# Splitting the decoder-weight load and moving setup work in a fused modulated feed-forward kernel

## What was changed

The decoder weights are loaded in two transfers, rows 0 to 7 in the place of the old one and the rest behind fc. Units 0 and 4 use rows 0 to 7 alone; unit 4 moves from step 0 to step -1, where it writes a hidden bank that the first group's hidden product waits for. The scale of fc is made after hidden chunk 0 instead of chunk 3 (VectorE: 2), that of the projection ahead of the first hidden maximum instead of behind it. ScalarE copies the combined weight a second time, into the convolution's buffer, and GpSimd instead of VectorE subtracts to make the low parts. The offset product is made in two halves, one ahead of the spread of the hidden scale and one behind it.

```diff
...
         ld_bias = sem("ld_bias")
         ld_w = {n: sem("ld_" + n) for n in raw}
         ld_conv = sem("ld_conv")
-        ld_units = sem("ld_units")
+        ld_units = [sem(f"ld_units{n}") for n in range(2)]
         ld_dec = sem("ld_dec")
         ld_ln = sem("ld_ln")
         ld_xt = [sem(f"ld_xt{n}") for n in range(2)]
...
             if not isinstance(n, int) or n > 0:
                 eng.wait_ge(s, n)
 
-        UNIT_ORDER = (0, 1, 2, 4, 5, 6, 7, 3)
+        UNIT_ORDER = (0, 4, 1, 2, 5, 6, 7, 3)
 
         def unit_bank(unit):
 
...
             sp.dma_start(modw_s[:, :, :], mod_w).then_inc(ld_mod, 16)
             sp.dma_start(xt_in[:, 0, :, :], x_t[:, :, 0:GT]).then_inc(ld_xt[0], 16)
             sp.dma_start(raw["w1"], w1_t.rearrange("p a b -> p (a b)")).then_inc(ld_w["w1"], 16)
-            sp.dma_start(decw_s, dec_w).then_inc(ld_units, 16)
+            sp.dma_start(decw_s[:, 0:8, :], dec_w[:, 0:8, :]).then_inc(ld_units[0], 16)
             sp.dma_start(raw["w2"], w2_t.rearrange("p a b -> p (a b)")).then_inc(ld_w["w2"], 16)
             sp.dma_start(xt_in[:, 1, :, :], x_t[:, :, GT:2 * GT]).then_inc(ld_xt[1], 16)
             sp.dma_start(convw_s[:, :, :], conv_w).then_inc(ld_conv, 16)
             sp.dma_start(convb_s[:, :], conv_b).then_inc(ld_conv, 16)
             sp.dma_start(raw["fc"], fc_t.rearrange("p a b -> p (a b)")).then_inc(ld_w["fc"], 16)
+            sp.dma_start(decw_s[:, 8:RANK, :], dec_w[:, 8:RANK, :]).then_inc(ld_units[1], 16)
             sp.dma_start(decb_s[:, :, :], dec_b).then_inc(ld_dec, 16)
             sp.dma_start(declw_s, dec_last_w).then_inc(ld_dec, 16)
             sp.dma_start(declb_s, dec_last_b.to_broadcast([P, P])).then_inc(ld_dec, 16)
...
                                         decb_s[:, k, :].unsqueeze(1).broadcast_to([P, BATCHES, RANK]), ALU.add)\
                   .then_inc(u_biased, 1)
 
+            def combined_low():
+
+                pool.wait_ge(sel_ready, 4)
+                for m in range(2):
+                    cols = slice(m * GT, (m + 1) * GT)
+                    pool.wait_ge(g_high, 2 * m + 2)
+                    for q in (1, 3):
+                        rows = slice(q * KP, q * KP + KP)
+                        if m or q > 1:
+                            pool.wait_ge(g_step, 2 * m + q // 2)
+                        nc.gpsimd.tensor_tensor(g_parts[rows, cols], cv[rows, m, :], g_parts[rows, cols].bitcast(F32),
+                                                ALU.subtract).then_inc(g_step, 1)
+
             def centred_proj():
 
                 pool.wait_ge(l1_tables, 2)
...
                     decoder_bias(0)
                     decoder_bias(1)
                 if isinstance(j, int) and s == 1:
+                    combined_low()
+                    pool.wait_ge(g_step, 4)
                     centred_proj()
                 if d is not None:
                     keep_x1(d)
...
 
                 act.wait_ge(h_psum, HC * n + c + 1)
                 wait_past(act, silu_done, HC * n + c - 3)
+                if isinstance(n, int) and n == 2 and c < 2:
+                    act.wait_ge(g_step, 4)
                 act.wait_ge(ld_conv, 32)
                 nc.scalar.activation(cv[:, c % 4, :], hbank[c % 4][:, :], ACT.Identity, bias=convb_s[:, c:c + 1],
                                      scale=convw_s[:, c, 1:2]).then_inc(tap1_done, 1)
...
                     act.wait_ge(g_ready, m + 1)
                     nc.scalar.activation(g_parts[:, m * GT:(m + 1) * GT], pbank[m][:, :], ACT.Copy)\
                       .then_inc(g_high, 1)
+                    act.wait_ge(silu_done, HC + 5 + m)
+                    nc.scalar.activation(cv[:, m, :], pbank[m][:, :], ACT.Copy).then_inc(g_high, 1)
 
             def take_x1t(g):
 
...
                         silu(num(b), c)
                 if setup == 0:
                     take_unit(1)
+                    weight_sum(3, "proj")
                     take_unit(2)
-                    weight_sum(3, "proj")
                     weight_sum(1, "w2")
-                    take_unit(4)
                     take_unit(5)
                 if setup == -1:
                     round_weight(0, "w1")
                     take_unit(0)
+                    take_unit(4)
                 if d is not None and setup != FINAL:
                     take_x1t(d)
                 if setup == 1:
...
                                         u_last_parts[64:128, :].bitcast(F32), ALU.subtract)\
                   .then_inc(u_last_step, 1)
 
-            def combined_weight():
-
-                for m in range(2):
-                    cols = slice(m * GT, (m + 1) * GT)
-                    dve.wait_ge(g_high, m + 1)
-                    for q in (1, 3):
-                        rows = slice(q * KP, q * KP + KP)
-                        nc.vector.tensor_tensor(g_parts[rows, cols], pbank[m][rows, :],
-                                                g_parts[rows, cols].bitcast(F32), ALU.subtract)\
-                          .then_inc(g_step, 1)
-
             def offset_table():
 
                 dve.wait_ge(offset_ready, 1)
...
                 for c in range(HC):
                     if b is not None:
                         conv(b, [c])
-                    if setup == 0 and c == 2:
+                    if setup == 0 and c == 0:
                         weight_scale(2)
                     if c in (1, 3) and a is not None:
                         demodulate(a, c // 2)
...
                     split_z(d)
                 if e is not None:
                     ln_tile(e, 0)
+                if setup == 0:
+                    weight_scale(3)
                 if b is not None:
                     hidden_max(b, 0)
-                if setup == 0:
-                    weight_scale(3)
-                if setup == 1:
-                    combined_weight()
                 if b is not None and d is not None and setup != FINAL:
                     split_z(d)
                 if e is not None:
...
                     pe.wait_ge(wsum_ready, {0: 1, 3: 2, 1: 3}[n])
                 pe.wait_ge(consts_ready, 9)
                 if n:
-                    pe.wait_ge(u_taken, {2: 1, 3: 2, 1: 3}[n])
+                    pe.wait_ge(u_taken, {2: 1, 3: 3, 1: 4}[n])
                 nc.tensor.matmul(total_at(n), ones[:, :], wsum[:, n:n + 1], start=True, stop=True)\
                   .then_inc(wtotal_ready, 1)
 
...
 
                 k, r = divmod(unit, KP // 8)
                 r *= 8
-                pe.wait_ge(ld_units, 16)
+                pe.wait_ge(ld_units[1 if r else 0], 16)
                 if unit == 0:
                     pe.wait_ge(wscale_step, 1)
-                elif unit >= 4:
+                elif unit == 4:
+                    pe.wait_ge(y_scaled, 2)
+                elif unit > 4:
                     pe.wait_ge(conv_done, unit + 1)
                 elif unit >= 2:
-                    pe.wait_ge(u_taken, unit - 1)
+                    pe.wait_ge(u_taken, 1 if unit == 2 else 3)
                     pe.wait_ge(wscale_step, 5 if unit == 2 else 9)
                 for q in range(min(8, RANK - r)):
                     mm = nc.tensor.matmul(unit_bank(unit)[:, q * BATCHES:(q + 1) * BATCHES],
...
                                           stop=(c == HC - 1))
                 mm.then_inc(lnsum_ready, 1)
 
-            def offset_product():
+            def offset_product(chunks):
 
                 pe.wait_ge(u_taken, UNITS)
                 pe.wait_ge(proj_quant, 3)
-                for c in range(HC):
+                for c in chunks:
                     mm = nc.tensor.matmul(pbank[1][:, 0:C], lnb_s[:, c:c + 1].broadcast_to([P, P]),
                                           raw["proj"][:, c * C:(c + 1) * C], start=(c == 0), stop=(c == HC - 1))
-                mm.then_inc(offset_ready, 1)
+                if HC - 1 in chunks:
+                    mm.then_inc(offset_ready, 1)
 
             def first_modulated():
 
...
                     pe.wait_ge(xq_lo_ready, 2 * n + 2)
                     if isinstance(n, int) and n == 0:
                         pe.wait_ge(w1_quant, 1)
-                if isinstance(n, int) and n == 1 and c < 4:
-                    pe.wait_ge(u_taken, c + 4)
+                if isinstance(n, int) and n < 2 and c < 4:
+                    pe.wait_ge(u_taken, 2 if n == 0 else c + 4)
                 if c >= 4:
                     pe.wait_ge(conv_done, HC * n + c - 3)
                 else:
...
                         first_modulated()
                     if setup == 0 and c == 6:
                         decoder_unit(1)
-                    if setup == 0 and c == 3:
+                    if setup == 0 and c == 0:
                         weight_total(2)
                     if c in (3, 5) and a is not None and setup != -1:
                         modulated(a, c // 2 - 1)
...
                 if d is not None:
                     transpose_x1(d)
                 if setup == 0:
```

(7 more changed lines are left out.)

## The computation

```python
def _L0_ffn_ref(x, w1, conv_w, conv_b, w2):
    h = bit_linear(x, w1)             # act_quant(x) times weight_quant(w1)
    h = depthwise_conv1d(h.transpose(0, 2, 1), conv_w, conv_b)
    h = h.transpose(0, 2, 1)
    h = jax.nn.silu(h)
    return bit_linear(h, w2)

def _L1_cond_ref(x, mu, W_dec, b_dec, V):
    U = (mu @ W_dec + b_dec).reshape(B, IN_DIM + 1, K)      # K = 30
    param = jnp.einsum('bik,kj->bij', U, V)
    weight = param[:, :-1, :]
    bias = param[:, -1, :]
    return jnp.einsum('bsd,bde->bse', x, weight) + bias[:, None, :]

def _L1_ffn_ref(x, W_fc, ln_w, ln_b, W_proj):
    h = jnp.einsum('btd,hd->bth', x, absmean(W_fc))         # ternary, by the mean of |W|
    h = jax.nn.gelu(h, approximate=False)
    h = layernorm(h, ln_w, ln_b)
    return jnp.einsum('bth,dh->btd', h, absmean(W_proj))

x = x + _L0_ffn_ref(_L0_cond_ref(x, cond_512, ...), w1, conv_w, conv_b, w2)     # x: 64 x 64 x 256
x = x + _L1_ffn_ref(_L1_cond_ref(x, cond_512, W_dec, b_dec, V), W_fc, ln_w, ln_b, W_proj)
```

## Where the time went without the edit

| what | value |
|---|---|
| median of 3 runs | 392.49 us (391.8 to 393.72) |
| the profiled execution's own time, its span | 392.56 us, 390.8 us |
| TensorE busy | 353.3 us, 90% |
| VectorE busy | 309.3 us, 79% |
| ScalarE busy | 278.2 us, 71% |
| GpSimd busy | 172.1 us, 44% |
| TensorE busy in the stretches 10 to 20, 20 to 30 and 30 to 40 us | 6.19, 8.59, 10.00 us |
| granted clock in these | 0.91, 0.50, 0.91 |
| TensorE busy in 50 to 60, 60 to 70 and 70 to 80 us | 5.47, 8.62, 10.00 us |
| granted clock in these | 0.79, 0.70, 1.00 |

### One profiled run, no edit

How to read it: one execution, slowest core, us unless ns; L and a number is a source line. 1 busy time by engine, 2 the same in 40 slices (tenths; PEclk the granted TensorE clock), 3 DMA queues, 4 the chain that set the end, 5 groups by cost and what they waited for, 6 DMA issues and landing times. The chain is left out here.

```text
span 390.8 us, 6257 instructions
## 1 busy us (share of the span) xinstructions
PE 353.3 (90%) x1922; PEld 296.4 (76%) x1922; DVE 309.3 (79%) x604; ACT 278.2 (71%) x385; POOL 172.1 (44%) x186
## 2 busy tenths in 40 slices
PE   3689967997799899999999899989998999998995
PEld 2478956876467788877888788878887888787885
DVE  2887898799869987898879897989798885884442
ACT  1726993895799669975997679957995789682810
POOL 3031749420759306940496039711951196113131
PEclk9958986999789999999999999999999999999999
DMA  8992029100000003000210012000100010010011
GB/s 262 411 393 76 0 84 337 65 2 0 1 3 1 2 0 108 2 0 3 69 39 0 0 43 65 0 0 0 56 0 2 0 55 2 0 55 0 2 54 54
DMA packets 13415, 21.91 MB, mean 56 GB/s; under 512 B 1744, under 2 KB 10576, under 8 KB 12752
## 3 DMA queue, kind: packets, MB, share of 16 engines
q1 hardware_dynamic: 12816, 21.42, 15.4%
q10 hardware_dynamic: 576, 0.20, 0.4%
HBM read 17.42 MB, written 4.19 MB: 55 GB/s over the span
## 5 line engine op out<-in xcount | busy, mean ns | idle before, releaser
L1397 PE MATMUL pbank<-wst,gelu 128*128 128x258 f32 x512 | 124.1, 385 | 0.1
L1397 PEld LDWEIGHTS pbank<-wst,gelu 128*128 128x128 f32 x512 | 93.1, 190 | 11.8 <-issue 0.2
L431 POOL TENSOR_TENSOR rstd<-ln_stat,minus_half 128x1 f32<-128x1 f32 x32 | 17.9, 561 | 138.0 <-DVE ln_stat L989 138.0
L548 ACT ACTIVATE hid<-cv 128x512 f32<-128x512 f32 x64 | 71.1, 1167 | 0.9 <-DVE cv L896 0.2
L888 DVE SCALAR_TENSOR_TENSOR cv<-hbank,convw_s,cv 128x504 f32<-128x504 f32 x64 | 47.2, 740 | 18.5 <-ACT cv L541 18.0
L541 ACT ACTIVATE cv<-hbank,convb_s,convw_s 128x512 f32<-128x512 f32 x64 | 48.9, 777 | 12.6 <-PE hbank L1277 9.8
L622 ACT ACTIVATE hq<-hq_int 128x1024 bf16<-128x1024 int8 x32 | 36.2, 1133 | 23.4 <-DVE hq_int L935 23.4
L1277 PE MATMUL hbank<-xq_hi,w1q 128*128 128x512 f32 x128 | 44.7, 432 | 2.6 <-DVE xq_lo L880 2.2
L452 POOL TENSOR_TENSOR square_sum<-square_sum,square 128x512 f32<-128x512 f32 x36 | 46.1, 1280 | 1.8
L896 DVE SCALAR_TENSOR_TENSOR cv<-hbank,convw_s,cv 128x504 f32<-128x504 f32 x64 | 46.8, 734 | 0.0
L1277 PE MATMUL hbank<-xq_lo,w1q 128*128 128x512 f32 x128 | 42.8, 417 | 0.0
(11 more groups left out here) (160 smaller groups left out, 593.1 us busy)
## 6 DMA issues: line engine op xcount, KB each, us to landing
xt_in<-in_x_t SPq DMA_DIRECT2D x8, 512.0 KB, 5.5
xs<-in_x SPq DMA_DIRECT2D x8, 512.0 KB, 8.0
xs<-in_dec_w SPq DMA_DIRECT2D x1, 3840.0 KB, 16.5
out<-xs SPq DMA_DIRECT2D x7, 512.0 KB, 3.1
hid<-in_w_t SPq DMA_DIRECT2D x1, 1024.0 KB, 8.0
gelu<-in_w_t SPq DMA_DIRECT2D x1, 1024.0 KB, 18.5
gelu<-in_fc_t SPq DMA_DIRECT2D x1, 1024.0 KB, 19.9
gelu<-in_proj_t SPq DMA_DIRECT2D x1, 1024.0 KB, 12.0
```

Of the source, the lines that this page charges most:

```text
L548: nc.scalar.activation(hid[:, :, c], cv[:, c % 4, :], ACT.Silu).then_inc(silu_done, 1)
L1397: nc.tensor.matmul(pj[:, 0:C + 2], gelu[:, p, c, t * P:(t + 1) * P], wst[:, c, :], start=(c == 0), stop=(c == HC - 1))
```

## A guess before measuring

The setup's single waits between TensorE, VectorE and ScalarE were taken to shift the end, TensorE being busiest afterwards. Offset product 2.3 + decoder 0.5 + low parts 0 = 2.8 us from 392.5, so 389.7 us, 8 in 10 between 387.6 and 391.9.

## Timing with the edit

The edit cost 0.81% of the run time.

| | before | with the change |
|---|---|---|
| median of 20 runs each | 393.50 us (391.06 to 395.49) | 396.12 us (394.95 to 399.40) |
| ratio to before | 1 | 1.0081, 95% interval 1.0063 to 1.0100 |
| profiled execution, its span | 392.56 us, 390.8 us | 398.72 us, 396.9 us |
| VectorE instructions in the page | 604 | 600 |

The kernel is slower by 0.8%, some 3 us. The profiled execution of the changed kernel took 2.6 us more than the median of its 20, so the difference of the spans is larger than the loss.

A forecast was written before the change was run, and what follows sets the result against it.

The forecast's parts named there:

- The low parts leave VectorE: 0 us.: Setup, low parts: 2.86 us leave VectorE, which waited 0.56 us for z anyway, so it only idles more: 0 us.
- Half of the offset product fits into the idle time: 2.3 us.: Setup, around the hidden scale's spread: 2.7 us of product fits almost into TensorE's idle time; spread slips 0.4, next group gains 2.3 us.
- The first decoder units follow without a pause: 0.5 us.: Setup: both first units follow the first modulated product without a pause; the first hidden product may start some 0.5 us sooner.
- The sum, 2.8 us.: Whole kernel: 2.3 us from the offset product plus 0.5 us from the decoder, from 392.5 to 389.7 us.
- The way named for a loss: Setup: low clock, two units at 3.68 us delay transposes 1 us; fc sum wait and ScalarE copies eat the rest: 393.5 us.

## Review

### Why the prediction was wrong

The forecast was a gain of 2.8 us, to 389.7 us; the time was 396.12 us against 393.50 us. The main cause of the loss is a stall of VectorE at the loop's jump back, which the forecast did not have in its sum. Taking the four low-part subtractions out of VectorE's program ahead of the loop moved the loop in its code; behind the jump VectorE then idled 2.56 and 3.30 us, marked "issue", although the data it was to read were there; TensorE idled 3.87 us for VectorE, and part of the next 8 us ran at the lower clock. Four small VectorE instructions put in ahead of the loop, at either of two places, took the idle times away: the changed kernel then took 390.57 and 391.43 us, 0.6% less than the kernel before beside it. The same four behind the loop left it at 396.01 us.

- **"The low parts leave VectorE: 0 us."** This is the step that failed. In its own stage it was read rightly: VectorE still waited 1.28 us for z, the result of the low-rank product, GpSimd was done at 95.47 us, 2.2 us ahead of the fc product at 97.70 us, and from the first group's product with w2 to the fc product it took 17.51 us in all seven profiles, with the low parts on either engine. But the term was put at nothing without asking what else the four instructions did in VectorE's program. With this part alone put into the kernel before, the time rose by 1.1%, with the same two idle times and almost nothing lost in the setup (72.50 us from the first token product to the product with w2, against 72.25); behind that product it lost 4.4 us.
- **"Half of the offset product fits into the idle time: 2.3 us."** Right in kind and of about the right size, though no run made this part alone. From the first convolution to the first product with w2 it took 48.10 to 48.66 us in the four profiles of the whole change and 50.41 to 50.62 us in the three kernels with the offset product in one piece, so 1.8 to 2.5 us less; the moved scales and units are in that too. The spread of the hidden scale was to slip by 0.4 us: counted from the transposes of the hidden maximum ahead of it, it came 0.3 to 0.9 us later than before, since the first half of the product took 2.98 to 3.65 us and not 2.7.
- **"The first decoder units follow without a pause: 0.5 us."** With the stall taken away by four instructions in the old place, the first convolution did start 0.49 us earlier (28.72 us instead of 29.21). But in the four profiles of the whole change it came between 1.5 us earlier and 0.1 us later than before, counted from the first token product, so the size is not settled. The units ran at the full clock (granted 1.00), 1.90 us where the waiting one had taken 3.68 (granted 0.50), and then TensorE idled 2.19 us for VectorE, so they no longer set the time. Behind the first convolution the gain was given back: with the sum of fc asked for behind the first hidden chunk instead of the fourth, TensorE waited 0.84 us for it, VectorE 1.88 us ahead of the second chunk (0.96 before), and its clipping of the second group started at 46.94 us instead of 45.78. That price was named among the risks, not in the sum.
- **The sum, 2.8 us.** From the first token product to the product with w2, the setup got shorter by 2.1 to 3.6 us in the four profiles of the whole change. Without the stall the time was 0.6% below that of before, about 2.3 us, by the ratios; the medians were 1.55 and 2.63 us lower. So the gains of the sum came, and the stall ate them and more.
- **The way named for a loss** (a low clock at the first units, the wait for the sum of fc, more copies on ScalarE) was not the one that came: the units ran at the full clock in the changed kernel's profile, 1.89 and 1.97 us, and the wait for fc left the setup shorter all the same. The time it gave, 393.5 us, was 2.6 us too low.

In the changed kernel's own profile the first tokens also came 3 us later than before (10.46 us against 7.41). That is not the main cause of the loss: with the load split alone the time was 1.0011 of before (0.9972 to 1.0050), and the first product on them started between 7.41 and 9.60 us in the other six profiles, at 7.59 us in one with the split load and at 9.46 in one without. A smaller cost of the split load, up to 0.5%, is not excluded.

That the idle time is spent on reading instructions again is inferred: the profile says only "issue". What is shown is that it comes and goes with four instructions ahead of the loop, and that queue 14, which carries instructions, read 16 packets instead of 11 in all three profiles with the stall and in none of the four without. In each of the three, one packet was read within each of the two idle times; in the other four, none in the 12 us behind VectorE's first instruction of the second pass. Which engine the packets were for, the profile does not say. The Trainium skill, page "Runtime: NRT & Kernel Launch", section "Instruction fetch mechanics", describes such a thing: an engine holds two blocks of instructions that are refilled in order, and a taken branch whose target isn't among them has to wait for a fetch. The runs agree with it in kind; its statement gives no time for the stall, which was 5.7 to 5.9 us of VectorE's time here. Where the blocks begin in this program was not measured, nor whether fewer than four instructions would do.

### What to carry to other kernels

A loop that runs on several engines has a place in each engine's code, and taking instructions away ahead of it can cost more than they did: here four, 2.86 us of work that held nothing up, cost some 5 us. When a change is slower and the stages that it touches are not, look at the jump back of each loop for idle time for "issue" that the kernel before does not have there, and at the packets of the instruction queues within it. A few tiny instructions put ahead of the loop, and the same ones behind it, tell the place of the loop from everything else in two runs.

### What the runs showed of the hardware

- The stall was steady: 2.56 + 3.30, 2.57 + 3.11 and 2.55 + 3.21 us in three kernels, at the one jump back of the loop, whose body runs twice.
- In four of the five kernels with GpSimd's subtractions, four scalings of VectorE took 3.22 to 3.25 us while these ran (5.49 to 5.54 us for four of 32x512, where VectorE had needed 2.86), and 1.13 us in the two kernels without them. Here the changed kernel:

```profile
89.77 3.22 DVE L881 TENSOR_SCALAR y<-y,y_back 128x256 f32<-128x256 f32 x4
```

  In the fifth, the changed kernel with the four small instructions in the old place, it was the other way round: the scalings took 1.14 us and GpSimd's subtractions 6.12 us. What decides between the two was not looked into. Neither was on the path, since the 17.51 us from the product with w2 to the fc product did not change.

- The first product on the tokens starts at times that differ by 3 us between the seven profiles (7.41 to 10.46 us), mostly waiting for their transfer, which has the same transfers ahead of it in its queue each time.
